# Scores of the first query tile: from one matmul over zero-padded keys to row-tiled pairs at the head of the burst

## The chip, the cores and the metric

One NeuronCore of one Trainium2 chip. The time is the device time of the whole program in microseconds (us); lower is better. The kernel is written instruction by instruction for each engine: TensorE (PE in the profile; its weight loads are PEld), VectorE (DVE), ScalarE (ACT), GpSimd (POOL) and SyncE (SP), which only issues DMAs. The engines run at the same time and wait for each other through semaphores that are written out by hand.

## The reference, cut to what matters

```python
x = x + 0.5 * ffn(layernorm(x))        # 8 experts, x is (4, 512, 128)
x = x + attn(layernorm(x))             # 16 heads of 64, causal
x = x + 0.5 * ffn(layernorm(x))

# attn, where the change is:
q = einsum('bsd,hde->bshe', x, W_q) + b_q
k = einsum('bsd,hde->bshe', x, W_k) + b_k
scores = einsum('bqhe,bkhe->bhqk', q, k) * 64 ** -0.5
scores = where(causal, scores, -inf)
pattern = softmax(scores, axis=-1)
z = einsum('bhqk,bkhe->bqhe', pattern, v)
```

Everything is float32. For one sequence the scores of a head are 512 x 512; the causal mask makes query tile qi (rows 128 qi to 128 qi + 127) need only the first 128 (qi + 1) keys.

## The kernel before, in words

Three phases follow each other: the first feed-forward block, the attention, the second feed-forward block. The attention is a loop of 32 steps, one for each of the 4 sequences (b) and 8 pairs of heads (p), numbered g = 8b + p. Partitions 0 to 63 of q and k hold the first head of the pair, partitions 64 to 127 the second.

The loop is a software pipeline. In step g TensorE issues in this order (`step`, lines 933 to 1007):

- the burst of scores, `scores(p, 0)`, `scores(p, 2)`, `scores(p, 4)` (lines 876 to 888). Each call makes one query tile for both heads. q and k are split into a high and a low part in the type float32r, and each score is the sum of three products (q_lo k_hi, q_hi k_lo, q_hi k_hi). Each product of each head is a matmul on 64 rows of the array, and the two heads are issued one after the other as a pair on the two halves of the rows. `QI_OF = (1, 3, 2, 0)` gives the order of the query tiles, so the pairs are 256, 512 and 384 columns wide. Each head of each tile is a "chunk" (s = 0 to 7), with a PSUM bank in `CHUNK_BANK`;
- `times_v` of step g - 2 (line 908, plain float32, 16 records in the trace);
- `first_scores(p)` (line 890): query tile 0, both heads in one group of three matmuls on all 128 rows. Its moving operand is k0_hi or k0_lo, 256 columns: the first 128 keys twice, once with the rows of the second head set to zero, once with those of the first. These copies are made on GpSimd by `first_keys` (line 368), two instructions a step;
- `project_qk` for k of the next step, transposes 0 of step g - 1, `project_qk` for q, transposes 1, `project_v`, then transposes 2 to 5; in steps with p = 1 or 2 of later sequences also half of the output projection of the sequence before (line 929).

VectorE in step g: a copy out of transposes of g - 2, then `mask_max` for chunks 0 to 5 (line 665: adds the mask, takes the row maximum), `reciprocals` of chunks 0 to 3, the evacuation of v (line 658), `mask_max` for chunks 6 and 7, a piece of a layer norm in steps that have one (`norm_work`, line 96: all steps of the first sequence, and p = 3 to 6 of the later ones; lines 551 to 565), a copy of transposes 0 (line 688), `reciprocals` of chunks 4 to 7, `qk_low` for k and q of the next step (line 614), a copy of transposes 2. The next burst waits for that q_lo. ScalarE does the exponentials (line 495) in the order of the chunks, with the evacuation of z between the sixth and the seventh. GpSimd divides by the row sums (`divide`, line 377), four chunks after each `reciprocals`, then makes the key copies of the next step.

Waits around the change: `first_scores` waits for k0_ready and for four masked chunks, since it writes bank SCORE[2] of chunk 2; `project_qk` for k writes the bank of chunk 1; transposes 0 and 1 write the banks of chunks 4 and 5 and wait for 5 and 6 masked chunks; transposes 2 wait for all 8.

Of the kernel before, what the change touches and what calls it, by code (L numbers as in the profile page):

```python
# [20 lines left out]
P = 128  # L21
# [5 lines left out]
def macaron_kernel(nc, resid, W_q, W_k, W_v, W_o, b_q, b_k, b_v, b_o, aln_w, aln_b,  # L27
# [41 lines left out]
    def has_v(g):  # L69

        return g < G - 3
# [10 lines left out]

    QI_OF = (1, 3, 2, 0)

# [21 lines left out]
    with ExitStack() as ctx:  # L106
# [13 lines left out]
        table_loaded = sb("table_loaded", [P, 1])  # L120
        head_rows = sb("head_rows", [P, 2])
        half_pow = sb("half_pow", [P, TB])
# [33 lines left out]

        k0_hi = sb("k0_hi", [P, 2, 2 * P], F32R)
        k0_lo = sb("k0_lo", [P, 2, 2 * P], F32R)
        v_sb = sb("v_sb", [P, TB, H * DH])
# [66 lines left out]
        qk_hi_ready = sem("qk_hi_ready")  # L226
        head_rows_ready = sem("head_rows_ready")
        k0_ready = sem("k0_ready")
        s_full = sem("s_full")
# [14 lines left out]
        K_BANK = SCORE[1]  # L244
        CHUNK_BANK = [SCORE[0], SCORE[1], SCORE[2], SCORE[3], PT[0], PT[1], SCORE[2], SCORE[2]]
        T_BANK = [PT[0], PT[1], SCORE[2], SCORE[3], PT[0], PT[1]]
# [79 lines left out]
        @block.gpsimd  # L326
        def _(pool):
            pool.memset(ident[:], 0.0).then_inc(pool_init, 1)
            pool.memset(mask[:], 0.0).then_inc(pool_init, 1)
            pool.memset(half_pow[:], -0.5).then_inc(pool_init, 1)  # L330
            pool.memset(head_rows[:], 1.0).then_inc(pool_init, 1)
            pool.wait_ge(pool_init, 4)
            pool.affine_select(out=ident[:], in_=ident[:], compare_op=ALU.not_equal, fill=1.0, base=0,
                               pattern=[[-1, P]], channel_multiplier=1).then_inc(ident_ready, 1)
            tri = mask[:, S - P:S]
            pool.affine_select(out=tri, in_=tri, compare_op=ALU.is_ge, fill=NEG, base=0,
                               pattern=[[-1, P]], channel_multiplier=1).then_inc(mask_ready, 1)
            for h, (base, slope) in enumerate(((DH - 1, -1), (-DH, 1))):
                rows = head_rows[:, h:h + 1]
                pool.affine_select(out=rows, in_=rows, compare_op=ALU.is_ge, fill=0.0, base=base,  # L340
                                   pattern=[[0, 1]], channel_multiplier=slope).then_inc(head_rows_ready, 1)

            def rstd(n, par):

                pool.wait_ge(var_ready, n + 1)
                pool.tensor_tensor(st_rstd[:, par, :], st_var[:, par, :], half_pow[:], ALU.pow).then_inc(rstd_ready, 1)  # L346

            for n in range(8):
                rstd(n, n % 2)

            for i in range(3):
                pool.wait_ge(wsplit_hi, i + 1)
                pool.tensor_tensor(wproj_lo[:, i, :], wproj[:, i, :], wproj_hi[:, i, :],
                                   ALU.subtract).then_inc(wsplit_ready, 1)
            for n in range(8, 12):
                rstd(n, n % 2)

            def add_bo(b):

                pool.wait_ge(normed, TB * norms_up_to(1, b, 0))  # L360
                for t in range(b * TB, (b + 1) * TB):
                    pool.tensor_tensor(x_res[:, t, :], x_res[:, t, :], bo_row[:], ALU.add).then_inc(bo_added, 1)

            pool.wait_ge(bo_in, 16)
            add_bo(0)
            add_bo(2)

            def first_keys(count, par):

                pool.wait_ge(kq_ready, count)  # L370
                for k0, k in ((k0_hi, k_hi), (k0_lo, k_lo)):
                    pool.tensor_tensor(k0[:, par, :].rearrange("p (h t) -> p h t", h=2),
                                       k[:, par:par + 1, 0:P].broadcast_to([P, 2, P]),
                                       head_rows[:].rearrange("p (h a) -> p h a", a=1).broadcast_to([P, 2, P]),
                                       ALU.mult).then_inc(k0_ready, 1)

            def divide(g, p, half):

                pool.wait_ge(rec_ready, g * 2 + (half + 1))
                for s in range(4 * half, 4 * half + 4):  # L380
                    qi, h = QI_OF[s // 2], s % 2
                    chunk = prob[:, p % 2, h, Q_AT[qi]:Q_AT[qi] + P * (qi + 1)]
                    pool.tensor_tensor(chunk, chunk, row_rec[:, p % 2, s:s + 1].broadcast_to([P, P * (qi + 1)]),  # L383
                                       ALU.mult).then_inc(prob_ready, 1)

            def step(b, p):
                g = b * NP + p
                if g in (2, 6):
                    add_bo(g // 2 if g == 6 else 1)
                divide(g, p, 0)  # L390
                divide(g, p, 1)
                if g < G - 1:
                    first_keys(g * 2 + 3, (p + 1) % 2)
                norm = norm_work(g)
                if norm and norm[2] % 2 == 0:
                    rstd(norm[0], norm[0] % 2)

            pool.wait_ge(head_rows_ready, 2)
            first_keys(1, 0)
            walk(step)  # L400
            rstd(LOOP_NORMS + 2 * B - 2, 0)
            rstd(LOOP_NORMS + 2 * B - 1, 1)
# [3 lines left out]
        def _(act):  # L406
# [104 lines left out]
            def step(b, p):  # L511
                g = b * NP + p
                nxt, par = (p + 1) % NP, (p + 1) % 2
                if g >= 2:
                    evac_pt(*before(b, p, 2), 5)
                for s in range(6):
                    exp_chunk(g, p, s)
                if g >= 2:
                    evac_z(*before(b, p, 2))
                if g in (4, 8):  # L520

                    act.wait_ge(xin_ready, 2 + g // 4)
                    high(1 if g == 4 else 3)
                exp_chunk(g, p, 6)
                exp_chunk(g, p, 7)
                if g < G - 1:
# [20 lines left out]
        def _(dve):  # L547
# [117 lines left out]
            def mask_max(b, p, s):  # L665
# [3 lines left out]
                w = P * (qi + 1)  # L669
                dve.wait_ge(s_full, g * CPP + s + 1)  # L670
                src = CHUNK_BANK[s][:, 0:w] if qi > 0 else CHUNK_BANK[s][:, h * P:(h + 1) * P]
                dve.tensor_tensor_reduce(prob[:, p % 2, h, Q_AT[qi]:Q_AT[qi] + w], src,  # L672
# [24 lines left out]
            def step(b, p):  # L697
# [8 lines left out]
                if g in (4, 8):  # L706
                    dve.wait_ge(xin_full, 2 + g // 4)
                    x_affine(1 if g == 4 else 3, ZT).then_inc(xin_ready, 1)
                for s in range(6):
                    mask_max(b, p, s)  # L710
                reciprocals(g, p % 2, 0)
                if g >= 2 and has_v(g - 1):
                    evac_v(v_place(g - 1)[1], v_place(g - 1)[0], g)
                mask_max(b, p, 6)
                mask_max(b, p, 7)
                if g < 2:
# [53 lines left out]
        def _(pe):  # L770
# [105 lines left out]
            def scores(p, s):  # L876


                qi = QI_OF[s // 2]
                w = P * (qi + 1)  # L880
                q = slice(qi * P, (qi + 1) * P)
                for n, (a, c) in enumerate(((q_lo, k_hi), (q_hi, k_lo), (q_hi, k_hi))):
                    for h in range(2):
                        rows = slice(h * DH, (h + 1) * DH)
                        ins = pe.matmul(CHUNK_BANK[s + h][:, 0:w], a[rows, p % 2, q], c[rows, p % 2, 0:w],  # L885
                                        start=(n == 0), stop=(n == 2))
                        if n == 2:
                            ins.then_inc(s_full, 1)

            def first_scores(p):  # L890

                q = slice(0, P)
                split_matmul(CHUNK_BANK[6][:, 0:2 * P], q_hi[:, p % 2, q], q_lo[:, p % 2, q],
                             k0_hi[:, p % 2, :], k0_lo[:, p % 2, :]).then_inc(s_full, 2)

# [37 lines left out]
            def step(b, p):  # L933
                nb, nxt = (b, p + 1) if p + 1 < NP else (b + 1, 0)
                g = b * NP + p

                pe.wait_ge(kq_ready, g * 2 + 2)
                scores(p, 0)
                if g == 1:
                    pe.wait_ge(s_masked, CPP)  # L940
                if g >= 2:
                    for e in range(2):
                        pe.wait_ge(pt_evac[e], (g - 2) * 3 + 2)
                scores(p, 2)
                if g == 0:
                    pe.wait_ge(xin_ready, 2)
                if g >= 2:
                    for e in range(2):
                        pe.wait_ge(pt_evac[e], (g - 2) * 3 + 3)
                scores(p, 4)  # L950

# [8 lines left out]

                pe.wait_ge(k0_ready, g * 2 + 2)
                pe.wait_ge(s_masked, g * CPP + 4)
                first_scores(p)
                if g < G - 1:
                    project_qk(nb, nxt, 1, K_BANK)
                if g >= 1:
                    pe.wait_ge(s_masked, g * CPP + 5)
                    transposes(*before(b, p, 1), 0)
                if g < G - 1:
                    project_qk(nb, nxt, 0, Q_BANK)  # L970
                if g >= 1:
                    pe.wait_ge(s_masked, g * CPP + 6)
                    transposes(*before(b, p, 1), 1)
# [16 lines left out]
                if g >= 1:  # L990
                    pe.wait_ge(s_masked, g * CPP + CPP)
                    transposes(*before(b, p, 1), 2)
# [79 lines left out]
```

## Time and profile before

| | us |
|---|---|
| median of 3 runs | 448.82 (447.27 to 451.74) |
| the profiled execution, its own time | 449.3 |
| span of its instructions | 447.4 |
| TensorE busy / VectorE busy | 411.2 (92%) / 338.7 (76%) |
| ScalarE busy / GpSimd busy | 297.9 (67%) / 253.3 (57%) |

The span runs from the first to the last instruction of the profiled execution; its time is 1.9 us longer. Busy shares are averages over the whole program. The attention loop fills the span from about 60 to about 390 us. To read a stage one needs the chain of waits (which instruction released which) and the timeline of each engine.

### The profile page before, as it was taken

The page shows a single profiled execution, that of the slowest core. Times are in us where ns is not written, and L with a number is a line of the kernel's source. Part 1 is how long each engine was busy: PE and PEld are TensorE (multiplying, and loading weights), DVE is VectorE, ACT ScalarE, POOL GpSimd, SP SyncE. Part 2 cuts the span into 40 slices and gives each one's busy share as a digit, 9 for nine tenths or more (in the row PEclk, how much of TensorE's full clock was granted, in tenths as well). Part 3 has the DMA queues.
Part 4 walks back from the last instruction along what each step waited for, and adds up shares of the span by engine and source line. Part 5 has one row for each costly group of instructions (what it writes and reads, how often), then busy time and mean ns, then how long its engine had stood idle before and what let it go on. Part 6 is the DMA issues. An engine that isn't in the chain of part 4 may idle for free.

```text
span 447.4 us, 8289 instructions
## 1 busy us (share of the span) xinstructions
PE 411.2 (92%) x2769; PEld 309.7 (69%) x2769; DVE 338.7 (76%) x1119; ACT 297.9 (67%) x814; POOL 253.3 (57%) x375
## 2 busy tenths in 40 slices
PE   2799966899999999999999999999999998999996
PEld 1586844677666688766677787667788765679783
DVE  6797766699999867899987669998856999634211
ACT  1475575487877766678787667778855877743553
POOL 4272516586888765486787447776744868600000
PEclk9999988899999999999999999999999999999999
DMA  6981080000100000010000000000000000001511
GB/s 185 247 242 52 1 236 1 0 1 2 48 1 0 2 1 2 1 49 2 0 2 2 0 1 15 34 2 1 1 1 2 1 1 1 1 1 36 153 47 48
DMA packets 24085, 15.96 MB, mean 36 GB/s; under 512 B 7086, under 2 KB 20844, under 8 KB 24044
## 3 DMA queue, kind: packets, MB, share of 16 engines
q1 hardware_dynamic: 24044, 15.44, 12.5%
q8 instruction: 23, 0.38, 0.4%
q14 instruction: 18, 0.15, 0.1%
HBM read 12.29 MB, written 1.05 MB: 30 GB/s over the span
## 4 chain that ended last, share of the span: by engine, by line
PE 62%; DVE 31%; ACT 4%; issue 1%; DMA 1%; POOL 0%; DVEq 0%
PE bank L920 15%; PE bank L885 11%; DVE x_norm L564 8%; PE bank L929 6%; PE bank L904 6%; PE bank L811 5%; PE bank L773 4%; PE bank L822 4%; DVE probT L688 4%; DVE stats L554 3%; DVE q_lo L617 3%; DVE prob L672 3%; PE bank L775 3%; PE bank L774 3%; DVE k_lo L617 3%; ACT prob L495 3%
## 5 line engine op out<-in xcount | busy, mean ns | idle before, releaser
L383 POOL TENSOR_TENSOR prob<-prob,row_rec 128x256 f32<-128x256 f32 (+3 forms) x256 | 176.7, 724 | 106.0 <-DVE row_rec L679 106.0
L495 ACT ACTIVATE prob<-prob,neg_max 128x256 f32<-128x256 f32 (+3 forms) x256 | 140.7, 551 | 61.4 <-DVE neg_max L672 61.4
L672 DVE CUSTOM_DVE_ANT_0 prob<-bank,mask 128x256 f32<-128x256 f32 (+3 forms) x256 | 110.1, 484 | 9.4 <-PE bank L775 7.6
L904 PE MATMUL bank<-ident,prob 128*128 128x128 f32 x640 | 89.1, 276 | 4.8 <-DVE probT L688 3.3
L904 PEld LDWEIGHTS bank<-ident,prob 128*128 128x128 f32 x640 | 75.6, 141 | 21.4 <-DVE probT L688 7.4
L920 PE MATMUL bank<-probT,v_sb 128*64 128x256 f32 (+3 forms) x512 | 76.0, 439 | 0.0
L505 ACT COPY probT<-bank 128x512 f32<-128x512 f32 (+1 forms) x96 | 48.6, 512 | 25.3 <-PE bank L904 24.0
L688 DVE COPY probT<-bank 128x512 f32<-128x512 f32 (+1 forms) x96 | 55.4, 592 | 13.0 <-PE bank L904 12.9
L920 PEld LDWEIGHTS bank<-probT,v_sb 128*64 128x64 f32 x512 | 33.9, 136 | 42.8 <-issue 37.6
L346 POOL TENSOR_TENSOR st_rstd<-st_var,half_pow 128x4 f32<-128x4 f32 x24 | 24.4, 1018 | 52.1 <-DVE st_var L559 52.1
L495 ACT ACTIVATION_READ_ACCUMULATOR prob<-prob,neg_max 128x1 f32 x256 | 48.1, 188 | 0.0
L885 PE MATMUL bank<-k_hi,q_lo 64*128 64x256 f32 (+2 forms) x192 | 36.0, 371 | 11.1 <-DVE q_lo L617 10.0
L424 ACT ACTIVATE prob<-bank,consts 128x256 f32<-128x256 f32 x64 | 26.6, 471 | 18.8 <-PE bank L811 18.4
L885 PE MATMUL bank<-k_hi,q_hi 64*128 64x256 f32 (+2 forms) x192 | 32.6, 335 | 0.0
L885 PE MATMUL bank<-k_lo,q_hi 64*128 64x256 f32 (+2 forms) x192 | 32.5, 335 | 0.0
L885 PEld LDWEIGHTS bank<-k_hi,q_lo 64*128 64x128 f32 x192 | 18.1, 184 | 20.6 <-DVE q_lo L617 15.0
L811 PE MATMUL bank<-x0T,w_sb 128*128 128x256 f32 x128 | 30.2, 382 | 0.8 <-DVE x0T L596 0.8
L929 PE MATMUL bank<-wo,zT 128*128 128x128 f32 x256 | 29.7, 275 | 0.0
L822 PE MATMUL bank<-prob,w_sb 128*128 128x256 f32 x128 | 29.6, 379 | 0.0
L773 PE MATMUL bank<-xT_hi,wproj_lo 128*128 128x512 f32 x64 | 29.1, 455 | 0.4 <-DVE xT_lo L612 0.4
L929 PEld LDWEIGHTS bank<-wo,zT 128*128 128x128 f32 x256 | 29.2, 192 | 0.1
L564 DVE TENSOR_SCALAR x_norm<-x_norm,mean_var,st_rstd 128x128 f32<-128x128 f32 x48 | 27.5, 633 | 1.5 <-POOL st_rstd L346 1.1
(77 smaller groups left out, 669.8 us busy)
## 6 DMA issues: line engine op xcount, KB each, us to landing
w_sb<-in_L_ffn_w SPq DMA_DIRECT2D x32, 256.0 KB, 3.9
x_res<-in_L_attn_resid_stream SPq DMA_DIRECT2D x4, 256.0 KB, 3.5
xcur_hi<-xT_hi SPq DMA_DIRECT2D x4, 256.0 KB, 2.3
xcur_lo<-xT_lo SPq DMA_DIRECT2D x4, 256.0 KB, 2.6
out_x<-x_res SPq DMA_DIRECT2D x4, 256.0 KB, 2.4
probT<-in_L_attn_W_q SPq DMA_DIRECT2D x1, 512.0 KB, 8.0
probT<-in_L_attn_W_k SPq DMA_DIRECT2D x1, 512.0 KB, 9.3
probT<-in_L_attn_W_v SPq DMA_DIRECT2D x1, 512.0 KB, 8.0
```

Of the source, the lines that this page charges most:

```text
L383: pool.tensor_tensor(chunk, chunk, row_rec[:, p % 2, s:s + 1].broadcast_to([P, P * (qi + 1)]), ALU.mult).then_inc(prob_ready, 1)
L495: act.activation(chunk, chunk, ACT.Exp, bias=neg_max[:, p % 2, s:s + 1], scale=-1.0, accum_out=row_sum[:, p % 2, s:s + 1]).then_inc(exp_do ...
L505: act.copy(probT[:, p % 2, h, PT_AT[c]:PT_AT[c] + PT_WIDTH[c]], bank[:, 0:PT_WIDTH[c]]).then_inc(pt_evac[1], 1)
L564: dve.tensor_scalar(tile(dst, b, t), tile(src, b, t), mean_var[:, par, t, 0:1], st_rstd[:, par, t:t + 1], ALU.subtract, ALU.mult).then_inc ...
L672: dve.tensor_tensor_reduce(prob[:, p % 2, h, Q_AT[qi]:Q_AT[qi] + w], src, mask[:, S - w:S], -SCALE, BIG, ALU.add, ALU.min, neg_max[:, p % ...
L688: dve.tensor_copy(probT[:, p % 2, h, PT_AT[c]:PT_AT[c] + PT_WIDTH[c]], bank[:, 0:PT_WIDTH[c]]).then_inc(pt_evac[0], 1)
L811: ins = pe.matmul(H_BANK[par][c // 2][:, (c % 2) * 256:(c % 2) * 256 + 256].rearrange("p (m t) -> p m t", m=MB), w1_sb[:, e % NW, c * P:(c ...
L822: ins = pe.matmul(Y_BANK[par][:, 0:MB * P], w2_sb[:, e % NW, c, :], hT[:, par, c, :], start=(c == 0), stop=(c == FC - 1))
L885: ins = pe.matmul(CHUNK_BANK[s + h][:, 0:w], a[rows, p % 2, q], c[rows, p % 2, 0:w], start=(n == 0), stop=(n == 2))
L904: ins = pe.transpose(bank[:, at + (qi - key) * P:at + (qi - key + 1) * P], prob[:, p % 2, h, Q_AT[qi] + key * P:Q_AT[qi] + (key + 1) * P], ...
L920: ins = pe.matmul(ZT[h * DH:(h + 1) * DH, key * P:S], v_sb[:, key, cols], probT[:, p % 2, h, PT_OF_KEY[key]:PT_OF_KEY[key] + w], start=(ke ...
L929: ins = pe.matmul(bank[:, n * P:(n + 1) * P], zT[:, (b * NP + p) % ZSLOTS, t * P:(t + 1) * P], wo[:, p, :], start=(p == 0), stop=(p == NP ...
```

## The change

The query tiles are taken in the order 0, 1, 3, 2. Tile 0 is made by `scores` as three row-tiled pairs like the others, 128 columns wide, at the head of the burst. It shares the banks of tile 1: tile 0 is written to columns 256 to 383 of SCORE[0] and SCORE[1], tile 1 to columns 0 to 255 of the same banks. VectorE masks chunks 0 and 1 only once the matmuls of tile 1 in the same bank are done, so the first mask waits for s_full + 3 in place of + 1. `first_scores`, `first_keys`, head_rows, the copies k0_hi and k0_lo, and their semaphores are gone. VectorE now masks seven chunks, takes the first reciprocals, masks the last chunk and then evacuates v; ScalarE evacuates z after all eight exponentials; TensorE's transposes 0 and 1 wait for 7 and 8 masked chunks.

```diff
-    QI_OF = (1, 3, 2, 0)
+    QI_OF = (0, 1, 3, 2)
...
-        CHUNK_BANK = [SCORE[0], SCORE[1], SCORE[2], SCORE[3], PT[0], PT[1], SCORE[2], SCORE[2]]
+        CHUNK_BANK = [SCORE[0], SCORE[1], SCORE[0], SCORE[1], SCORE[2], SCORE[3], PT[0], PT[1]]
+        FIRST_AT = 2 * P
... gpsimd
-            def first_keys(count, par):
-                pool.wait_ge(kq_ready, count)
-                for k0, k in ((k0_hi, k_hi), (k0_lo, k_lo)):
-                    pool.tensor_tensor(k0[:, par, :]..., k[:, par:par + 1, 0:P]..., head_rows[:]..., ALU.mult).then_inc(k0_ready, 1)
...
-                if g < G - 1:
-                    first_keys(g * 2 + 3, (p + 1) % 2)
... scalar
-                for s in range(6):
+                for s in range(CPP):
                     exp_chunk(g, p, s)
                 if g >= 2:
                     evac_z(*before(b, p, 2))
...
-                exp_chunk(g, p, 6)
-                exp_chunk(g, p, 7)
... vector
-                dve.wait_ge(s_full, g * CPP + s + 1)
-                src = CHUNK_BANK[s][:, 0:w] if qi > 0 else CHUNK_BANK[s][:, h * P:(h + 1) * P]
+                dve.wait_ge(s_full, g * CPP + (s + 3 if qi == 0 else s + 1))
+                at = FIRST_AT if qi == 0 else 0
+                src = CHUNK_BANK[s][:, at:at + w]
...
-                for s in range(6):
+                for s in range(CPP - 1):
                     mask_max(b, p, s)
                 reciprocals(g, p % 2, 0)
+                mask_max(b, p, CPP - 1)
                 if g >= 2 and has_v(g - 1):
                     evac_v(v_place(g - 1)[1], v_place(g - 1)[0], g)
-                mask_max(b, p, 6)
-                mask_max(b, p, 7)
... tensor
                 pe.wait_ge(kq_ready, g * 2 + 2)
                 scores(p, 0)
+                scores(p, 2)
...
-                scores(p, 2)
+                scores(p, 4)
...
-                scores(p, 4)
+                scores(p, 6)
...
-                pe.wait_ge(k0_ready, g * 2 + 2)
                 pe.wait_ge(s_masked, g * CPP + 4)
-                first_scores(p)
                 if g < G - 1:
                     project_qk(nb, nxt, 1, K_BANK)
                 if g >= 1:
-                    pe.wait_ge(s_masked, g * CPP + 5)
+                    pe.wait_ge(s_masked, g * CPP + 7)
                     transposes(*before(b, p, 1), 0)
...
-                    pe.wait_ge(s_masked, g * CPP + 6)
+                    pe.wait_ge(s_masked, g * CPP + CPP)
                     transposes(*before(b, p, 1), 1)
```

## Rows read from the trace of the kernel before

**Rows 1.** The page: busy time of each engine, with share of the span and instructions.
```profile
PE 411.2 (92%) x2769; PEld 309.7 (69%) x2769; DVE 338.7 (76%) x1119; ACT 297.9 (67%) x814; POOL 253.3 (57%) x375
```
**Rows 2.** Who waited for whom: total us, times, longest.
```profile
PE bank L885 <- DVE q_lo L617: 10.0, 18, 3.6
DVE prob L672 <- PE bank L775: 7.6, 26, 0.8
```
**Rows 3.** Chain of waits, step 14 (layer norm work): start, us, what.
```profile
208.50 1.84 PE bank L885 x18
...
212.65 0.31 PE bank L773
...
213.24 0.29 DVE prob L672
...
217.64 0.67 DVE q_lo L617
...
218.36 1.84 PE bank L885 x18
```
**Rows 4.** Chain of waits, step 16 (no layer norm work).
```profile
227.34 1.77 PE bank L885 x18
...
231.41 0.31 PE bank L773
...
231.97 0.23 PE bank L773
...
236.25 1.77 PE bank L885 x13
```
**Rows 5.** Timeline, VectorE in step 14: start, us, engine, instruction, idle before it.
```profile
209.29 0.41 DVE L672 CUSTOM_DVE_ANT_0 prob<-bank,mask 128x256 f32<-128x256 f32 x1
...
212.16 0.08 DVE L672 DVE_READ_ACCUMULATOR2_ANT neg_max<- 128x1 f32 x1
...
212.29 0.18 DVE L679 RECIPROCAL row_rec<-row_sum 128x4 f32<-128x4 f32 x1
...
213.24 0.29 DVE L672 CUSTOM_DVE_ANT_0 prob<-bank,mask 128x128 f32<-128x128 f32 x1 [0.20 <-PE bank L775]
```
**Rows 6.** Timeline, two pairs of TensorE's burst of step 17.
```profile
236.40 0.28 PE L885 MATMUL bank<-k_lo,q_hi 64*128 64x256 f32 x2
...
236.52 0.28 PE L885 MATMUL bank<-k_hi,q_hi 64*128 64x256 f32 x2
```
**Rows 7.** Chain of waits, output projection of step 17: 16 matmuls of 128 columns.
```profile
245.16 3.57 PE bank L929 x32
```
**Rows 8.** Groups of instructions by shape: count, busy us, mean ns of one.
```profile
L904 PEld LDWEIGHTS bank<-ident,prob 128*128 128x128 f32 x640 | 75.6, 141 | 21.4 <-DVE probT L688 7.4 <-ACT probT L505 1.1 <-issue 0.6
L885 PEld LDWEIGHTS bank<-k_lo,q_hi 64*128 64x128 f32 x192 | 18.2, 185 | 1.3
```
**Rows 9.** Timeline, steps 0 and 1: the waits for masked chunks and for scores.
```profile
64.96 0.55 PE L773 MATMUL bank<-k_hi,q_lo 128*128 128x256 f32 x1 [2.58 <-DVE neg_max L672]
...
65.74 0.63 PE L773 MATMUL bank<-xT_hi,wproj_lo 128*128 128x512 f32 x1
...
73.25 0.39 PE L885 MATMUL bank<-k_hi,q_lo 64*128 64x256 f32 x2 [3.55 <-DVE q_lo L617]
...
73.91 0.42 DVE L672 CUSTOM_DVE_ANT_0 prob<-bank,mask 128x256 f32<-128x256 f32 x1 [0.71 <-PE bank L885]
...
76.06 0.55 PE L773 MATMUL bank<-k_hi,q_lo 128*128 128x256 f32 x1 [0.79 <-DVE neg_max L672]
```
**Rows 10.** Groups by shape on GpSimd: count, busy us, mean ns of one.
```profile
L383 POOL TENSOR_TENSOR prob<-prob,row_rec 128x512 f32<-128x512 f32 x64 | 65.3, 1041 | 0.0
...
L372 POOL TENSOR_TENSOR k_hi<-k_hi,head_rows 128x256 fp32r<-128x256 f32 x32 | 19.6, 613 | 2.4 <-DVE k_lo L617 2.4
```
**Rows 11.** Timeline, step 16: ScalarE's k_hi and VectorE's k_lo.
```profile
233.25 0.67 ACT L483 ACTIVATE k_hi<-bank,consts 128x512 fp32r<-128x512 f32 x1
...
233.95 0.75 DVE L617 SCALAR_TENSOR_TENSOR k_lo<-bank,consts,k_hi 128x512 fp32r<-128x512 f32 x1
```

More of the change, by code:

```diff
@@ L120, in macaron_kernel @@
         table_loaded = sb("table_loaded", [P, 1])
-        head_rows = sb("head_rows", [P, 2])
         half_pow = sb("half_pow", [P, TB])
@@ L155, in macaron_kernel @@
         k_lo = sb("k_lo", [P, 2, S], F32R)
-        k0_hi = sb("k0_hi", [P, 2, 2 * P], F32R)
-        k0_lo = sb("k0_lo", [P, 2, 2 * P], F32R)
         v_sb = sb("v_sb", [P, TB, H * DH])
@@ L226, in macaron_kernel @@
         qk_hi_ready = sem("qk_hi_ready")
-        head_rows_ready = sem("head_rows_ready")
-        k0_ready = sem("k0_ready")
         s_full = sem("s_full")
@@ L330, in _ @@
             pool.memset(half_pow[:], -0.5).then_inc(pool_init, 1)
-            pool.memset(head_rows[:], 1.0).then_inc(pool_init, 1)
-            pool.wait_ge(pool_init, 4)
+            pool.wait_ge(pool_init, 3)
             pool.affine_select(out=ident[:], in_=ident[:], compare_op=ALU.not_equal, fill=1.0, base=0,
@@ L337, in _ @@
                                pattern=[[-1, P]], channel_multiplier=1).then_inc(mask_ready, 1)
[L338 to L341, printed above, removed]
             def rstd(n, par):
@@ L366, in _ @@
             add_bo(2)
-            def first_keys(count, par):
-                pool.wait_ge(kq_ready, count)
-                for k0, k in ((k0_hi, k_hi), (k0_lo, k_lo)):
[L372 to L375, printed above, removed]
             def divide(g, p, half):
@@ L396, in step @@
                     rstd(norm[0], norm[0] % 2)
-            pool.wait_ge(head_rows_ready, 2)
-            first_keys(1, 0)
             walk(step)
@@ L881, in scores @@
                 q = slice(qi * P, (qi + 1) * P)
+                at = FIRST_AT if qi == 0 else 0
                 for n, (a, c) in enumerate(((q_lo, k_hi), (q_hi, k_lo), (q_hi, k_hi))):
@@ L884, in scores @@
                         rows = slice(h * DH, (h + 1) * DH)
-                        ins = pe.matmul(CHUNK_BANK[s + h][:, 0:w], a[rows, p % 2, q], c[rows, p % 2, 0:w],
+                        ins = pe.matmul(CHUNK_BANK[s + h][:, at:at + w], a[rows, p % 2, q], c[rows, p % 2, 0:w],
                                         start=(n == 0), stop=(n == 2))
@@ L888, in scores @@
                             ins.then_inc(s_full, 1)
[L890 to L894, printed above, removed]
             def transposes(b, p, k):
@@ L990, in step @@
                 if g >= 1:
-                    pe.wait_ge(s_masked, g * CPP + CPP)
                     transposes(*before(b, p, 1), 2)
```

## The prediction

> **What bounds the kernel now.** I read the busy times first: TensorE 92%, the others 57 to 76% [rows 1]. That is a mean over stages, so the waits come next: TensorE waits for q_lo in 18 steps, and VectorE waits for line 775, mostly the last matmul of first_scores, 26 times [rows 2]. The chain of waits then shows two kinds of step. In step 14 it goes burst, times_v, first_scores (212.65), masks of chunks 6 and 7 (213.24), layer norm, copies, q_lo (217.64), next burst: 9.86 us from 208.50 to 218.36 [rows 3]. Such a step ends on VectorE. In step 16 the chain stays on TensorE from burst to burst, 8.91 us [rows 4]. By line 96 layer norm work is in steps 0 to 7 and in p = 3 to 6 later. Taking out steps 0, 1 and 4, I count 17 steps of the first kind (the 18 waits without that of step 1) and 12 of the second. ScalarE and GpSimd never appear in these steps' chains.
>
> **What is removed.** GpSimd loses two instructions a step of 0.613 us each [rows 10], 39 us in all. I cost this at nothing: GpSimd is busy 57% and nothing on these chains waits for it. TensorE loses three 256-column matmuls. Their spacing is 0.12 us: pairs of that width start at 236.40 and 236.52 [rows 6], and from 231.41 to 231.97 the chain has 0.31 for the first and 0.25 for the other two [rows 4]. The first carries about 0.19 us of changeover from times_v; project_qk inherits it, so 0.36 us goes. On VectorE the wait of 0.20 us before chunk 6 goes, and with it a gap of 0.05 us before the reciprocals (212.24 to 212.29), since the first four exponentials are now the narrow ones [rows 5].
>
> **What is added, the number that decides.** Three pairs of 128 columns in float32r stand ahead of the burst; call their time x. Every float32r matmul of this trace has 256 columns or more, so x has no row and is bounded from both sides.
> Low end: in proportion to columns, half of 0.12 a pair, x = 0.17. Nothing in the code excludes that.
> Middle: weight loads. A load of 64x128 lasts 185 ns, a load for a transpose 141 ns [rows 8]; for the same 128 columns the float32r load seems to take one pass of 0.05 us more, about 0.1 us in all. If a load can't be passed by a shorter matmul, a pair stays at 0.115, x = 0.34.
> High end, with concurrent pairs: plain float32. The output projection does 16 matmuls of 128 columns in 32 records and 3.57 us, 0.223 us each [rows 7]: four passes of 128 columns at 2.4 GHz (0.213), where a float32r matmul of 512 columns takes 0.23 [rows 4], one pass. If float32r keeps its single pass only at the widths seen, a pair costs 0.223, x = 0.67. Without concurrency of the two row halves it is 0.446, x = 1.34.
> I take 0.67. The nearest row in width is the one of 128 columns, and it has four-byte operands and four passes; that float32r is fast is shown from 256 columns on alone. This is a choice between bounds and not a reading.
> That plain float32 takes four passes is what the Trainium skill says too (FP8 and Floating Point Precision, TensorE Precision Notes), and the trace agrees with 0.223 us; that page does not say what float32r does at 128 columns.
>
> **Effect per step at x = 0.67.** Ended by TensorE: +0.67 - 0.36 = +0.31, times 12 = +3.7.
> Ended by VectorE: masks of tile 0 now wait for tile 1. Where VectorE was waiting, the first mask started 0.66 us after the burst (73.25 to 73.91) [rows 9]; in step 14 it started 0.79 after (208.50 to 209.29), held by a copy [rows 3, 5]. So there was 0.13 of cover. Now it starts at 0.66 + 0.67 = 1.33, 0.54 later; behind it all eight masks run on without a wait, 0.25 less. Net +0.29, times 17 = +4.9.
> Step 4: VectorE reaches its masks late anyway (it applies xT first), so only the 0.2 is gained.
> Steps 0 and 1: TensorE stood 2.58 and 0.79 us for four masked chunks [rows 9]. A mask of 128 columns is 0.12 shorter than one of 256 (0.29 against 0.41) [rows 5]; four masks go from 256, 256, 512, 512 to 128, 128, 256, 256, so 2 x 0.12 + 2 x 0.25 = 0.75 earlier, and first_scores (64.96 to 65.74, 0.78 in that stretch) is gone from behind them: -1.5 in step 0, where x is hidden because VectorE is late. In step 1 x counts against it and transposes 0 wait for seven masks: -0.6.
> Sum: 3.7 + 4.9 - 0.2 - 2.1 = +6.3. The profiled execution took 449.3 (span 447.4), giving 455.6; it stands 0.5 above the median of 448.8, giving **455**.
>
> **Moved waits, costed at nothing.** Transposes 0 now wait for seven masks. The six masks of before took 2.95 us (209.29 to 212.24) for 2304 columns [rows 5]; the seven have 2176, some 2.8 us, so they end 1.33 + 2.8 = 4.1 us after the burst begins. TensorE gets there after burst and times_v (227.34 to 231.41, 4.07 us) and a k projection of some 0.8 us, plus x, at 5.5 [rows 4]. Cover is over 1 us. If VectorE came that late, every further delay would be TensorE's. project_qk for k still waits for four masks, now ended sooner. GpSimd's second half becomes 512, 512, 384, 384, about 3.7 us (1.04 each for the wide ones [rows 10]) against 2.3; transposes need it a whole burst and times_v later, over 2 us of cover. ScalarE does the same exponentials, the last two before the evacuation of z; k_hi ends at 233.92 with k_lo at 233.95 [rows 11], so ScalarE could delay k_lo by some 0.2 to 0.4 in steps ended by TensorE, where q_lo has 0.8 to spare. No DMA is moved.
>
> **Rivals.**
> (B) Loads set the pair, x = 0.34. TensorE steps: -0.02 x 12. VectorE steps: first mask 0.21 later, 0.25 saved: -0.04 x 17. Start: -2.5. Sum about -3.6, **445**. For it: 256-column pairs run at 0.115, close to the load. Against: no narrow row.
> (C) The other side: one pass, loads hidden, x = 0.17. TensorE steps -0.19 x 12 = -2.3; VectorE steps 0.04 - 0.25 = -0.21 x 17 = -3.6; start -2.7. Sum -8.6, **440**. It decides as soon as a pair is under 0.1 us. Against: the load of 185 ns per weight.
> The Trainium skill gives the rule that leads there (TensorE: Matmul & The Clock Gate, Phases on the wall clock): back-to-back time is columns over 2.4 GHz plus 2.5 ns, 55.6 ns at 128 columns; for 256 and 512 float32r columns the trace agrees (0.115 and 0.23), for 128 no row does.
> (D) Four passes and no concurrency of the row halves, x = 1.34: +0.98 x 12 + 0.96 x 17 - 1.5, about +26, **475**. Against: the wide pairs are concurrent (512 columns twice in 0.23).
> (E) The transposes' wait for seven masks binds after all, 0.3 us in each of 29 steps on top of B: 454.
>
> **Numbers.** The forecast has 0.50, B 0.27, C 0.10, D 0.07, E and the rest 0.06. The range holds the forecast with a pair at up to 0.27 us (+0.14 x 29 = 4), and B with 1.5 us either way: 443.5 to 459. It leaves out C and D. 1% (4.5 us) is what a measurement of this kernel can tell from none. Faster by over 1% (under 444.3): C and a third of B, 0.18. Within: the rest of B, the low part of the forecast, E: 0.34. Slower (over 453.3): 0.48.
>
> **What would show it.** Right: three 128-column pairs spaced 0.22 us ahead of the pairs of tile 1; first mask 1.3 us after the burst begins; no wait of VectorE between masks; steps 0.3 us longer in both kinds. B: spacing 0.11 and steps unchanged. C: spacing 0.06. Wrong altogether: transposes 0 waiting for masks, or k_lo waiting for ScalarE with the burst behind it.

## The result and the profile after

The changed kernel takes 433.48 us (4 runs, 432.35 to 435.1) against 450.05 us (4 runs): ratio 0.964, 95% interval 0.9577 to 0.9704. It is 3.6% faster. The forecast was 455 us and its range ended at 443.5.

The profiled execution has a span of 430.3 us against 447.4. First the busy times of the page after, to be held against [rows 1]:

```profile
PE 405.1 (94%) x2865; PEld 307.6 (71%) x2865; DVE 321.7 (75%) x1119; ACT 296.9 (69%) x814; POOL 216.8 (50%) x308
```

TensorE issues 96 matmuls more and is busy 6 us less. GpSimd is down by 36.5 us; the key copies alone were 39 [rows 10]. The unexpected number is VectorE's: the same 1119 instructions, and 17 us less.

Who waited for whom, in the changed kernel (total us, times, longest):

```profile
PE bank L861 <- DVE q_lo L592: 3.9, 2, 3.6
DVE prob L648 <- PE bank L861: 10.7, 25, 1.0
DVE k_lo L592 <- ACT k_hi L460: 4.5, 13, 0.8
```

TensorE waited for q_lo 18 times before [rows 2]: ahead of bursts 0 and 1, and at the end of 16 later steps. Now it waits twice, ahead of bursts 0 and 1. VectorE now waits for TensorE at the head of the burst, and ScalarE's k_hi holds k_lo a little in 13 steps without TensorE noticing.

The chain of waits over steps 14 and 15 (start, us, what):

```profile
198.50 2.11 PE bank L861 x24
200.61 2.30 PE bank L890 x16
202.91 0.43 PE bank L748
...
207.40 2.11 PE bank L861 x24
...
216.30 2.11 PE bank L861 x24
```

Step 14 is the one of [rows 3], with layer norm work. It went from 9.86 to 8.90 us, and its chain no longer leaves TensorE. Step 15 is of the kind of [rows 4], and also takes 8.90 (8.91 before). The starts of the 32 bursts give this table (us of the two profiled executions):

| stretch | before | after | saved |
|---|---|---|---|
| burst 0 to burst 2 | 27.04 | 22.43 | 4.6 |
| steps 2 to 8, in all | 67.95 | 63.32 | 4.6 |
| steps with p = 4 and 6, sequences 1 to 3 (each; step 30 apart) | 9.85 | 8.90 | 0.95 |
| steps with p = 3 and 5 there (each; step 29 apart) | 9.15, 9.28 | 8.90 | 0.25, 0.4 |
| steps 29 and 30 | 9.28, 9.85 | 8.46, 8.35 | 0.8, 1.5 |
| steps 15, 16, 23 and 24 (each) | 8.91 | 8.90 | 0.01 |
| burst 2 to burst 31, in all | 293.41 | 280.03 | 13.4 |
| burst 31 to the end of the span | 67.2 | 67.3 | 0 |

**TensorE's side.** The head of the burst in step 15, after:

```profile
207.49 0.28 PE L861 MATMUL bank<-k_lo,q_hi 64*128 64x128 f32 x2
...
207.60 0.28 PE L861 MATMUL bank<-k_hi,q_hi 64*128 64x128 f32 x2
...
207.72 0.33 PE L861 MATMUL bank<-k_hi,q_lo 64*128 64x256 f32 x2
...
208.32 0.29 DVE L648 CUSTOM_DVE_ANT_0 prob<-bank,mask 128x128 f32<-128x128 f32 x1 [0.41 <-PE bank L861]
```

Pairs of 128 columns follow each other by 0.11 to 0.12 us, as those of 256 do [rows 6]. x is 0.34 us, three times the spacing; issuing these three pairs twice (a_tile0_twice, below) lengthens a step by the same 0.34. The first mask starts 0.99 us after the burst (207.33 to 208.32).

**VectorE's side.** The normalising instructions of step 14 beside GpSimd's divisions, first the line of the chain of waits before, which names no wait, then the timelines. Before:

```profile
213.75 2.57 DVE x_norm L564 x4
```

```profile
212.54 3.18 POOL L383 TENSOR_TENSOR prob<-prob,row_rec 128x256 f32<-128x256 f32 x4 [0.88 <-DVE row_rec L679]
...
213.66 2.66 DVE L564 TENSOR_SCALAR x_norm<-x_norm,mean_var,st_rstd 128x128 f32<-128x128 f32 x4
```

After, from the timeline:

```profile
202.49 1.90 POOL L364 TENSOR_TENSOR prob<-prob,row_rec 128x128 f32<-128x128 f32 x4 [1.20 <-DVE row_rec L655]
...
203.38 1.60 DVE L539 TENSOR_SCALAR x_norm<-x_norm,mean_var,st_rstd 128x128 f32<-128x128 f32 x4
```

The same four instructions take 2.66 and 1.60 us in the timelines. Their spread over the loop says why. Single instructions, ns minimum/median/maximum, before and then after:

```profile
L564 DVE TENSOR_SCALAR x_norm<-x_norm,mean_var,st_rstd x20: 334/707/1153, 101.1 to 377.8; 128x128 f32<-128x128 f32 x20
...
L559 DVE TENSOR_SCALAR st_var<-mean_var x9: 641/769/1058, 93.3 to 367.6; 128x4 f32<-128x4 f32 x9
```

```profile
L539 DVE TENSOR_SCALAR x_norm<-x_norm,mean_var,st_rstd x20: 334/518/650, 96.9 to 360.6; 128x128 f32<-128x128 f32 x20
...
L534 DVE TENSOR_SCALAR st_var<-mean_var x9: 169/170/171, 89.3 to 352.5; 128x4 f32<-128x4 f32 x9
```

An addition on 128 x 4 numbers that takes 170 ns when undisturbed took 641 to 1058 ns. What was added is up to the length of a GpSimd instruction, 1041 ns for a 512-column division [rows 10].

The ends of the single instructions fit. Before, the first of the four in step 14 ended at 214.81 and the second at 215.81, each 0.08 us after a 512-column division (214.73 and 215.73); the other two, with GpSimd idle, took 0.34. Of the 45 normalising instructions and additions between bursts 2 and 31, 27 took over 0.05 us longer than undisturbed, and each ended 0.02 to 0.09 us after a GpSimd instruction. The durations of the 45 add up to 32.7 us before and 18.4 after, which is most of VectorE's 17 us.

The instructions that gather the statistics (bn_stats) also read SBUF, and all 36 overlapped GpSimd's work, yet took 0.27 to 0.29 us in both kernels.

The changed tile order put the divisions of 128, 128, 256 and 256 columns beside the layer norm, where those of 256, 256, 512 and 512 had been. All 16 steps that ended on q_lo have layer norm work. Of the other steps, 3, 7 and 8, whose chains also run over VectorE, got shorter by 0.5 to 0.6 us; the rest by at most 0.05. Step 8 has no layer norm work, and why it is shorter was not tested.

### The profile page after: what moved, and what is told of

It reads as the page before. It is cut to its first block, busy times and chain, and to the rows that moved or that the text cites. A ratio compares the mean times of both kernels' runs of the same rounds, so it can differ in the third digit from the quotient of the medians.

```text
span 430.3 us, 8349 instructions
## 1 busy us (share of the span) xinstructions
PE 405.1 (94%) x2865; PEld 307.6 (71%) x2865; DVE 321.7 (75%) x1119; ACT 296.9 (69%) x814; POOL 216.8 (50%) x308
## 4 chain that ended last, share of the span: by engine, by line
PE 83%; DVE 12%; ACT 2%; DMA 1%; issue 1%; POOL 0%; DVEq 0%
PE bank L890 16%; PE bank L874 15%; PE bank L861 15%; PE bank L899 7%; PE bank L748 6%; PE bank L786 5%; PE bank L749 5%; PE bank L750 5%; PE bank L797 4%; DVE x_norm L539 3%; PE bank L755 2%; PE bank L779 2%; DVE stats L529 2%; PE bank L822 2%; DVE prob L648 1%; ACT prob L472 1%
## 5 line engine op out<-in xcount | busy, mean ns | idle before, releaser
L364 POOL TENSOR_TENSOR prob<-prob,row_rec 128x128 f32<-128x128 f32 (+3 forms) x256 | 177.2, 723 | 126.8 <-DVE row_rec L655 126.6
L472 ACT ACTIVATE prob<-prob,neg_max 128x128 f32<-128x128 f32 (+3 forms) x256 | 140.2, 549 | 53.9 <-DVE neg_max L648 53.9
L648 DVE CUSTOM_DVE_ANT_0 prob<-bank,mask 128x128 f32<-128x128 f32 (+3 forms) x256 | 109.3, 483 | 11.1 <-PE bank L861 10.7
L874 PE MATMUL bank<-ident,prob 128*128 128x128 f32 x640 | 86.2, 274 | 2.0 <-DVE probT L664 1.8
L861 PE MATMUL bank<-k_hi,q_lo 64*128 64x128 f32 (+3 forms) x256 | 45.2, 349 | 4.3 <-DVE q_lo L592 3.9
L861 PE MATMUL bank<-k_hi,q_hi 64*128 64x128 f32 (+3 forms) x256 | 41.5, 320 | 0.0
L861 PE MATMUL bank<-k_lo,q_hi 64*128 64x128 f32 (+3 forms) x256 | 41.5, 320 | 0.0
L748 PE MATMUL bank<-xT_hi,wproj_lo 128*128 128x512 f32 x64 | 31.9, 498 | 2.1 <-DVE neg_max L648 1.7
L861 PEld LDWEIGHTS bank<-k_hi,q_lo 64*128 64x128 f32 x256 | 24.2, 185 | 12.5 <-DVE q_lo L592 5.4
L786 PEld LDWEIGHTS bank<-x0T,w_sb 128*128 128x128 f32 x128 | 23.9, 190 | 5.8 <-DVE x0T L571 2.3
```

The source lines that it names most:

```text
L472: act.activation(chunk, chunk, ACT.Exp, bias=neg_max[:, p % 2, s:s + 1], scale=-1.0, accum_out=row_sum[:, p % 2, s:s + 1]).then_inc(exp_do ...
L748: pe.matmul(out_ap, lo_w, hi_x, start=True, stop=False)
L786: ins = pe.matmul(H_BANK[par][c // 2][:, (c % 2) * 256:(c % 2) * 256 + 256].rearrange("p (m t) -> p m t", m=MB), w1_sb[:, e % NW, c * P:(c ...
L861: ins = pe.matmul(CHUNK_BANK[s + h][:, at:at + w], a[rows, p % 2, q], c[rows, p % 2, 0:w], start=(n == 0), stop=(n == 2))
L874: ins = pe.transpose(bank[:, at + (qi - key) * P:at + (qi - key + 1) * P], prob[:, p % 2, h, Q_AT[qi] + key * P:Q_AT[qi] + (key + 1) * P], ...
```

## The experiments

Theory P: VectorE's tensor_scalar on SBUF waits for the running GpSimd instruction, and the tile order helped by changing which divisions lie beside it. Theory C: VectorE was freed by the waits that went. Theory K: it was freed by the key copies that left GpSimd. Theory S: what the change saved in steps 0 and 1 comes from TensorE's earlier release from its wait for masked chunks there. Where TensorE's terms were open, theory L says that weight loads pace a narrow pair.

Medians of 4 runs each; "loop" is burst 2 to burst 31 in the profiled execution. The kernel before had 448.99 to 449.91 us beside them.

| run | us | ratio to before, interval | loop | burst 0 to 2 |
|---|---|---|---|---|
| before | 450.05 | | 293.4 | 27.0 |
| changed kernel | 433.48 | 0.964, 0.9577 to 0.9704 | 280.0 | 22.4 |
| b_narrow | 438.21 | 0.9726, 0.9679 to 0.9773 | 281.4 | 24.7 |
| b_defer_wide | 439.04 | 0.9783, 0.975 to 0.9815 | 282.1 | 27.2 |
| b_defer_kfirst | 437.20 | 0.9721, 0.9683 to 0.976 | 282.1 | 25.6 |
| a_wide_pool | 434.23 | 0.9644, 0.9612 to 0.9676 | 280.6 | 24.9 |
| a_keys_back | 434.63 | 0.9651, 0.962 to 0.9683 | 280.3 | 25.0 |
| a_window_wide | 445.33 | 0.9928, 0.9906 to 0.9951 | 292.5 | 23.4 |
| a_window_short | 435.76 | 0.9717, 0.969 to 0.9743 | 282.1 | 25.3 |
| a_defer_div | 434.90 | 0.9661, 0.9613 to 0.9708 | 280.3 | 25.3 |
| a_start_late | 435.84 | 0.9691, 0.9653 to 0.9729 | 280.0 | 26.2 |
| a_tile0_twice | 444.26 | 0.9867, 0.9836 to 0.9898 | 289.4 | 25.5 |
| a_tile0_half | 443.50 | 0.9888, 0.9845 to 0.993 | 289.3 | 23.2 |
| a_tile0_stat64 | 438.57 | 0.9748, 0.9708 to 0.9788 | 284.9 | 25.1 |

### b_narrow: less division beside the layer norm, in the kernel before

```diff
-                    chunk = prob[:, p % 2, h, Q_AT[qi]:Q_AT[qi] + P * (qi + 1)]
-                    pool.tensor_tensor(chunk, chunk, row_rec[:, p % 2, s:s + 1].broadcast_to([P, P * (qi + 1)]),
+                    w = P if qi == 3 else P * (qi + 1)
+                    chunk = prob[:, p % 2, h, Q_AT[qi]:Q_AT[qi] + w]
+                    pool.tensor_tensor(chunk, chunk, row_rec[:, p % 2, s:s + 1].broadcast_to([P, w]),
```

> The kernel before, with one edit on GpSimd: of the two 512-column divisions of the first half of a step only 128 columns are divided (the rest of tile 3 stays undivided). GpSimd then works 2.0 us instead of 3.2 us beside VectorE's layer norm, as in the changed kernel (1.9 us). Nothing else moves. Theory P (VectorE's tensor_scalar instructions on SBUF, the layer norm's, cannot run while a GpSimd instruction runs, so the order of the divisions is what paid): the normalising instruction falls from about 0.70 to 0.45 us, the steps with layer norm from 9.3 to 9.9 us to about 8.9, the kernel from 449 to about 437. Theory C (VectorE was freed by the waits that went and by the shorter chain through tile 0): no change, 449, within 1 us.

Measured: 438.2 us. Columns 128 to 511 of tile 3 stay undivided in this kernel. TensorE and VectorE issue exactly what they did before, first_scores and its wait are there, and yet every layer norm step of sequences 1 to 3 takes 8.91 us, but for the two short ones at the end. C is out as the main cause: shortening two GpSimd instructions did what C ascribes to the chain through tile 0. The loop falls from 293.4 to 281.4 us, 12 against the change's 13.4.

### b_defer_wide: the same relief by order alone, nothing left out

```diff
-                for s in range(4 * half, 4 * half + 4):
+                for s in (range(0, 2) if half == 0 else range(2, 8)):
...
-                divide(g, p, 1)
-                if g < G - 1:
-                    first_keys(g * 2 + 3, (p + 1) % 2)
                 norm = norm_work(g)
                 if norm and norm[2] % 2 == 0:
                     rstd(norm[0], norm[0] % 2)
+                if g < G - 1:
+                    first_keys(g * 2 + 3, (p + 1) % 2)
+                divide(g, p, 1)
```

> The kernel before, complete, with GpSimd's order alone changed: the first half divides only the two 256-column chunks, the two 512-column ones go behind the second reciprocals, and rstd and the key copies go ahead of them. TensorE and VectorE issue what they did before. Theory P: GpSimd's work beside the layer norm falls from 3.2 to 1.2 us, layer norm steps go from 9.3 to 9.9 toward 8.9 to 9.1, the kernel from 449.9 to 437 to 441; a small loss if transposes now wait for the last divisions. Theory C: 449 or slower.

Measured: 439.0 us. GpSimd does all its work, key copies too, in another order, and about two thirds of the gain is there (10 to 11 of 16.6 us); in the loop it is 11.3 of 13.4. Single normalising instructions of this kernel:

```profile
L564 DVE TENSOR_SCALAR x_norm<-x_res,mean_var,st_rstd x20: 330/338/668, 84.3 to 349.7; 128x128 f32<-128x128 f32 x20
```

### a_wide_pool: a wide GpSimd instruction ahead of the layer norm, in the changed kernel

```diff
                 pool.wait_ge(rec_ready, g * 2 + (half + 1))
+                if half == 0:
+                    pool.tensor_tensor(pool_scratch[:, 0, :], pool_scratch[:, 1, :], pool_scratch[:, 1, :],
+                                       ALU.mult).then_inc(scratch_done, 1)
...
+                pool.wait_ge(scratch_done, g + 1)
```

> The changed kernel, with one extra GpSimd multiplication of 512 columns (about 1.04 us) on a scratch tile ahead of the first half of the divisions, so that GpSimd again works 2.9 us beside the layer norm. Theory P: normalising instructions back to 0.6 to 0.7 us, layer norm steps back above 8.9, the kernel at 441 to 445 instead of 433.5. Theory C: no change, since GpSimd has 50% idle time and its divisions are not waited for: 433 to 434.

Measured: 434.2 us, not the 441 to 445 that P was said to give. P as first put, by the sum of GpSimd's work, failed here. The timeline shows where the extra microsecond went:

```profile
204.46 1.04 POOL L365 TENSOR_TENSOR pool_scratch<-pool_scratch 128x512 f32<-128x512 f32 x1 [1.22 <-DVE row_rec L662]
...
204.68 0.69 DVE L640 TENSOR_TENSOR v_sb<-bank,bv_row 128x512 f32<-128x512 f32 x1
205.29 1.61 DVE L546 TENSOR_SCALAR x_norm<-x_norm,mean_var,st_rstd 128x128 f32<-128x128 f32 x4
205.45 1.93 POOL L370 TENSOR_TENSOR prob<-prob,row_rec 128x128 f32<-128x128 f32 x4
```

It ran beside the last mask and the evacuation of v, which read PSUM and one SBUF operand, and was nearly over when the layer norm began. The norm again had the narrow divisions beside it. So the place and the width of single instructions should count, and the next two runs were made for that.

### a_window_wide and a_window_short: the same GpSimd time, in long or in short instructions

Both put extra additions between the second and the third division; the first (512, 512) columns, the second five times 128.

```diff
+                    if s == 1:
+                        pool.wait_ge(scratch_done, g * 2)
+                        at = 0
+                        for w in (512, 512):
+                            pool.tensor_tensor(pool_scratch[:, at:at + w], mask[:, 0:w], mask[:, 0:w],
+                                               ALU.add).then_inc(scratch_done, 1)
+                            at += w
```

> The changed kernel, with two extra GpSimd additions of 512 columns (1.04 us each, on a scratch tile) between the second and the third division of the first half, so that they lie in time where VectorE has its layer norm (in a_wide_pool the extra one had ended before it). Theory P in its sharper form (each tensor_scalar on SBUF waits for the GpSimd instruction that is then running to end, so width and place of single GpSimd instructions count, not the sum): normalising instructions rise from 0.47 to 0.65 us or more in the mean, st_var from 0.17 to 0.6 or more, steps with layer norm from 8.90 to 9.2 to 9.9, the kernel from 433.5 to 438 to 444. Theory C: no change, 433 to 435.

> As a_window_wide, but the same GpSimd time (2.0 us) in five additions of 128 columns, 0.40 us each. If a VectorE instruction waits for one GpSimd instruction at a time, a short one costs it at most 0.4 us: normalising instructions 0.45 to 0.6 us, the kernel within 0 to 3 us of the changed one and clearly below a_window_wide. If the sum of GpSimd's work in the window counts (bandwidth shared): the same as a_window_wide, 438 to 444.

Measured: 445.3 and 435.8 us. One timeline line each of GpSimd and VectorE, first the wide kernel, then the short one:

```profile
210.53 2.04 POOL L372 TENSOR_TENSOR pool_scratch<-mask 128x512 f32<-128x512 f32 x2
210.71 3.09 DVE L548 TENSOR_SCALAR x_norm<-x_norm,mean_var,st_rstd 128x128 f32<-128x128 f32 x4
```

```profile
207.74 1.84 POOL L372 TENSOR_TENSOR pool_scratch<-mask 128x128 f32<-128x128 f32 x5
207.91 1.39 DVE L548 TENSOR_SCALAR x_norm<-x_norm,mean_var,st_rstd 128x128 f32<-128x128 f32 x4
```

Two microseconds of GpSimd in two pieces stretch four normalising instructions to 3.09 us; in five pieces they take 1.39. Each normalising instruction waits for the GpSimd instruction then running, and gets its turn before the next. A sharing of bandwidth by the sum of GpSimd's work would have stretched both alike. In the wide kernel the steps that normalise (p = 4 and 6) are at 10.07 us (9.86 in the kernel before), those with p = 3 and 5 stay at 8.90, and the loop is at 292.5. So 12.5 of the 13.4 us go with every other part of the change in place, though not in the same steps.

### a_keys_back: the key copies' load at its old place

```diff
                 divide(g, p, 1)
+                if g < G - 1:
+                    pool.wait_ge(kq_ready, g * 2 + 3)
+                    pool.wait_ge(scratch_done, g * 2 + 1)
+                    for i in range(2):
+                        pool.tensor_tensor(pool_scratch[:, 2 * i, 0:2 * P]..., pool_scratch[:, 1:2, 0:P]...,
+                                           pool_scratch[:, 1, 0:2 * P]..., ALU.mult).then_inc(scratch_done, 1)
```

> The changed kernel, with two extra GpSimd multiplications of 256 columns each (0.61 us, on a scratch tile) at the place where the key copies stood, behind the divisions of the step. Theory P: they run beside VectorE's masks and copies, which read PSUM, so they cost nothing: 433 to 435. Theory K (taking 39 us of key copies off GpSimd is what paid, wherever they stood): back up by several us, 438 to 446.

Measured: 434.6 us, loop 280.3. Theory K falls: 38 us of GpSimd work (31 times two instructions of 0.61 us) came back and cost about 1 us or nothing.

### a_defer_div: no GpSimd work beside the layer norm at all

```diff
-                pool.wait_ge(rec_ready, g * 2 + (half + 1))
+                pool.wait_ge(rec_ready, g * 2 + 2)
...
-                divide(g, p, 0)
-                divide(g, p, 1)
                 norm = norm_work(g)
                 if norm and norm[2] % 2 == 0:
                     rstd(norm[0], norm[0] % 2)
+                divide(g, p, 0)
+                divide(g, p, 1)
```

> The changed kernel with all eight divisions behind the second reciprocals and rstd ahead of them, so that GpSimd is idle beside the layer norm. Normalising instructions then near 0.33 us. Since all steps of the changed kernel already end on TensorE (8.90 us, 12.47 with the output projection), the gain should be spent: 433 to 434 (theory P with TensorE as the new bound). If VectorE or GpSimd still held a step: 430 to 432. A loss of 1 to 5 us if transposes now wait for the last divisions.

Measured: 434.9 us, loop 280.3. The normalising instructions now all take the undisturbed time:

```profile
L539 DVE TENSOR_SCALAR x_norm<-x_norm,mean_var,st_rstd x20: 338/341/345, 99.4 to 362.6; 128x128 f32<-128x128 f32 x20
```

Another 0.5 us off VectorE per apply step, and no step is shorter. The changed kernel's loop is bounded by TensorE; what contention is left costs nothing. No version tried beats the changed kernel.

### a_tile0_twice, a_tile0_half, a_tile0_stat64: what paces a narrow pair

All three issue three extra pairs for tile 0 ahead of the real ones. The first repeats them in full, the second with 64 moving columns, the third with 64 stationary columns.

```diff
+                if qi == 0:
+                    for n, (a, c) in enumerate(((q_lo, k_hi), (q_hi, k_lo), (q_hi, k_hi))):
+                        for h in range(2):
+                            rows = slice(h * DH, (h + 1) * DH)
+                            pe.matmul(CHUNK_BANK[s + h][:, at:at + w], a[rows, p % 2, q], c[rows, p % 2, 0:w],
+                                      start=(n == 0), stop=(n == 2))
```

> The changed kernel with the three 128-column pairs of tile 0 issued twice in each step. If all steps now end on TensorE, the total rises by 30 to 32 times what three pairs cost. At 0.115 us a pair (rival B of the prediction, weight loads set the pace): +10 to +11, 444. At 0.055 (one pass of columns, loads hidden): +5, 439. At 0.223 (four passes, the forecast): +21, 454. If the steps did not end on TensorE: less than +3.

> The changed kernel with three extra pairs for tile 0 ahead of the real ones, on 64 moving columns instead of 128, the stationary side 128 columns as before. Theory L (weight loads set the pace of a narrow pair): the extra pairs cost as much as those of 128 columns did when doubled (+10.8 us, 444.3): 443 to 445. Theory M (moving columns set it, at two array cycles a column): half, +5.3, 439. One cycle a column and loads hidden: +2.7.

> As a_tile0_half, but the extra three pairs have 64 stationary columns and 128 moving ones (they write 64 partitions, which the real pairs write again). Theory L (weight loads set a narrow pair's pace, by their columns): +5 instead of +10, 438 to 440, unless the other tile shape costs a changeover of its own (then the spacing inside the three shows it: 0.055 to 0.06). A fixed cost for each pair whatever its shape: +10, spacing 0.11.

Measured: 444.3, 443.5 and 438.6 us; loop +9.3, +9.3 and +4.9 against the changed kernel. Step 14's length goes from 8.90 to 9.24, 9.24 and 9.09. The spacing shows in the timelines, first with 64 moving columns, then with 64 stationary ones:

```profile
211.27 0.28 PE L862 MATMUL bank<-k_lo,q_hi 64*128 64x64 f32 x2
211.38 0.28 PE L862 MATMUL bank<-k_hi,q_hi 64*128 64x64 f32 x2
211.49 0.31 PE L867 MATMUL bank<-k_hi,q_lo 64*128 64x128 f32 x2
```

```profile
211.09 0.22 PE L862 MATMUL bank<-k_lo,q_hi 64*64 64x128 f32 x2
211.15 0.22 PE L862 MATMUL bank<-k_hi,q_hi 64*64 64x128 f32 x2
211.21 0.28 PE L867 MATMUL bank<-k_hi,q_lo 64*128 64x128 f32 x2
```

Halving the moving columns leaves 0.11 us a pair; halving the stationary ones makes it 0.06. The weight load sets the pace (L). The last case also shows that 128 moving columns of float32r fit in 0.06 us, where plain float32 takes 0.223 [rows 7]: no slower mode at 128 columns. In the Trainium skill (TensorE: Matmul & The Clock Gate, LDWEIGHTS) a load takes its columns over 1.2 GHz; the estimates by it are 107 ns for 128 columns and 53 for 64, and the spacings 0.11 and 0.06 agree.

### b_defer_kfirst and a_start_late: the first two steps

The first has b_defer_wide's edit and, in steps 0 and 1, the k projection ahead of first_scores behind two masked chunks. The second makes the changed kernel's k projection wait for six masked chunks in place of four there.

```diff
+                if g < 2:
+                    pe.wait_ge(s_masked, g * CPP + 2)
+                    project_qk(nb, nxt, 1, K_BANK)
...
-                if g < G - 1:
+                if 2 <= g < G - 1:
                     project_qk(nb, nxt, 1, K_BANK)
... the second run
-                pe.wait_ge(s_masked, g * CPP + 4)
+                pe.wait_ge(s_masked, g * CPP + (6 if g < 2 else 4))
```

> b_defer_wide (439.0) with one more edit in steps 0 and 1: the k projection goes ahead of first_scores and waits for two masked chunks, where before it stood behind first_scores and so behind four. It tests whether the rest of the gain (steps 2 to 31 of b_defer_wide already take 282.1 us against 280.0 of the changed kernel, but the two first steps 27.2 against 22.4) lies in the wait of steps 0 and 1. Theory S (it does, with the clock that TensorE loses or keeps there): 434 to 437, the first two steps at 23 to 25 us. Otherwise: 439.

> The changed kernel; in steps 0 and 1 the k projection waits for six masked chunks instead of four (about 1.2 us later). Theory S: +1.2 to +2.5 in step 0 and 0 to 1.2 in step 1, more than 1.2 where TensorE's granted clock falls to the lower level in the longer idle time: 435 to 438. Otherwise, if TensorE's other waits in these steps cover it: 433.5.

Measured: 437.2 us against 439.0 without the edit, and 435.8 against 433.5. Both move the way theory S says, by 1.8 and 2.4 us, while their loops stay as they were (282.1, 280.0). But b_defer_kfirst misses the expected 23 to 25 us for the two steps (25.6) and lies at the upper end of the total. The granted clock takes part. Windows of five us of each (PE busy, PEld, DVE, ACT, POOL, then the granted clock PEclk, and DMA), the changed kernel and then a_start_late:

```profile
65.00:70.00 5.00, 2.94 (x12) 2.05 (x12) 4.71 (x21) 4.58 (x14) 1.90 (x4) 1.00 0.12 33
```

```profile
65.00:70.00 5.00, 4.07 (x11) 3.23 (x12) 2.15 (x10) 4.52 (x14) 1.90 (x4) 0.66 0.02 4
```

TensorE runs about as many instructions at full clock in one, and, by the mean of 0.66, for about two thirds of the window at 1.2 GHz in the other. The step times differ also where TensorE's waits in them do not: step 0 took 10.9 us in the profiled executions of the changed kernel, a_tile0_half (which has more to do in it) and a_window_wide, and 12.5 in a_defer_div, a_wide_pool, a_keys_back, a_tile0_twice, a_tile0_stat64 and a_window_short. Against these six, step 0 of a_start_late (13.57) is 1.1 us longer, about the 1.2 by which its wait was put off. And in b_narrow, where neither the wait nor first_scores was touched, step 1 took 11.00 us against 13.55 before; in the window 75 to 80 us its granted clock was 1.00, and 0.50 before. So of the 4.6 us that the two profiles show for steps 0 and 1, the wait explains 1 to 2, and the rest may be the clock in single executions. How much of it the change gives in the median stays open.

## Why the prediction was wrong, point by point

**What bounds the kernel: right in kind.** Two kinds of step, one ended by VectorE and one by TensorE; in the loop the change saved almost all of its time in the former. The count was read wrongly: two of the 18 waits are ahead of bursts 0 and 1, so 16 steps from step 2 on ended on q_lo, step 4 among them. The 17 steps with layer norm work that the sum used are these without step 4, and steps 3 and 7. Step 8, counted as ended by TensorE, was not: its 9.52 us ran over ScalarE and VectorE, and it saved 0.6.

**"I cost this at nothing" (GpSimd): the step that failed.** It argued that nothing on the chains waits for GpSimd, and took VectorE's durations as given. The wait for GpSimd was inside those durations. The chain showed 2.57 us for four normalising instructions that take 1.11 us from first start to last end undisturbed (a_defer_div), and the profile does not name it as a wait. The prediction looked at the reordered divisions (second half 3.7 against 2.3 us) only for who needs their results, and did not ask what VectorE does while the first half runs. Its price is the largest term that the sum lacks: 11 to 12 of 13.4 us in the loop by b_defer_wide and b_narrow, 12.5 by a_window_wide. No rival named it, so even (C), the most hopeful, was 6.5 us too high. The Trainium skill has the rule (SBUF — State Buffer, Who interferes with whom): tensor_scalar can run in a mode that uses VectorE's second pair of SBUF ports, which GpSimd needs too, and whoever is first holds it for its whole instruction. The trace agrees, in the 334 ns of the undisturbed and the 1153 ns of the worst instruction before, and in that the masks of 512 columns, which read PSUM, took 683 ns before and 685 after; which mode an instruction ran in, no row shows.

**x: the second step that failed, the wrong bound was chosen.** Measured 0.34, rival (B), not 0.67. This is 9.9 us of the forecast's error (+6.3 in its sum against -3.6 in (B)'s); what (B) still lacked is 13 us, most of it the contention. The forecast rested on the row nearest in width, a plain float32 matmul, though the rows of the weight loads spoke of the operation itself: 185 against 141 ns for the same columns. With x = 0.34, (B) gave -0.02 for a step ended by TensorE; measured -0.01. The first mask at 0.66 + x = 1.00 came at 0.99.

**Steps ended by VectorE.** (B) gave -0.04, measured -0.25 to -1.5 (step 30); what was missing is the contention. In most of them the gain stops at 8.90 us, where TensorE takes over.

**Steps 0 and 1.** (B) had -2.5, and the two profiles show -4.6. That an earlier release of TensorE shortens them held in both tests, with 1 to 2 us; the clock was not in the sum.

**Costed at nothing, and right:** the transposes' wait for seven masks, the later evacuation of z, GpSimd's longer second half (3.61 us in step 14), the delay of k_lo by ScalarE (0.25 us in the step after step 14, hidden).

## What to carry to other kernels

A duration in a profile can hold a wait. Compare the fastest and the median instance of the same instruction and shape before using the mean; where they differ by the length of an instruction on GpSimd, look at what GpSimd runs at that time. When a change reorders GpSimd's work, ask what VectorE does beside each piece: short GpSimd instructions next to tensor_scalar on SBUF, long ones next to instructions that read PSUM. For narrow matmuls, price the weight load before the columns.

## What was not expected of the hardware

- Normalising instructions of 128 columns: 0.34 us alone, 0.83 in the mean beside two 512-column GpSimd instructions, 0.41 beside five of 128 columns. Each VectorE instruction lost at most the rest of one GpSimd instruction, so the width of single GpSimd instructions counts, and not GpSimd's busy time alone.
- Float32r pairs on 64 rows: 0.11 us a pair with 128 stationary columns at 64, 128 and 256 moving columns, 0.06 with 64 stationary and 128 moving ones. The loads of the two row halves run at the same time: in the burst shown the two load records of a pair start 2 to 4 ns apart, and the pair takes 0.11 us, as one transpose with a full load of 128x128 does (12 in 1.31 us of the chain before).
- Kernels with the same waits of TensorE in step 0 took 10.9 or 12.5 us for it in single profiled executions; from 65 to 70 us the granted clock was 1.00 in the changed kernel (10.9) and 0.66 in a_defer_div (12.5).
